# One-hot comparison and key weighing of a graph layer's sums in halves of four cells

**Profile.** One profiled execution on the slowest core, in us unless ns is written; L12 is line 12 of the kernel. 1 busy time (PEld: TensorE's weight loads), 2 busy tenths in 40 slices (PEclk: granted clock), 3 DMA queues, 4 the chain that ended last, 5 costly groups with the idle time before them and its releaser, 6 DMA issues. The chain is left out here.

```text
span 12505.4 us, 240162 instructions
## 1 busy us (share of the span) xinstructions
PE 9415.0 (75%) x58497; PEld 7573.8 (61%) x58498; DVE 5878.5 (47%) x12333; ACT 5846.0 (47%) x15502; POOL 5276.8 (42%) x5246
## 2 busy tenths in 40 slices
PE   5888888888887999896666666666657777777777
PEld 5877887788785777564444444444445455555555
DVE  6666666666665777212333333333343333333333
ACT  5666666666664444102444444444443333333334
POOL 5555565555550000000444444444414445555554
PEclk8999999999998999897888888888878888888988
DMA  3111111111111222453222222222211111111111
GB/s 104 36 35 35 34 35 34 35 35 35 34 32 55 113 113 113 150 191 123 77 76 76 76 75 76 77 76 76 76 51 51 46 48 50 48 49 49 50 49 51
DMA packets 466279, 827.25 MB, mean 66 GB/s; under 512 B 160873, under 2 KB 333102, under 8 KB 446127
## 3 DMA queue, kind: packets, MB, share of 16 engines
q0 software_dynamic: 193536, 455.41, 12.6%
q1 hardware_dynamic: 272430, 368.67, 8.5%
HBM read 672.16 MB, written 151.40 MB: 66 GB/s over the span
## 5 line engine op out<-in xcount | busy, mean ns | idle before, releaser
L1688 POOL DMA_INDIRECT x<-table,p_gidx x1632 | 1542.6, 945 | 3574.4 <-ACT p_gidx L1725 3159.6
L630 POOL DMA_INDIRECT g_G<-table,g_runs x1776 | 2008.0, 1131 | 1475.9 <-ACT g_Gw L729 1015.6
L2189 POOL DMA_INDIRECT c_G<-table,c_gidx x1632 | 1540.1, 944 | 1510.9 <-ACT c_gidx L2243 977.7
L1769 PE MATMUL p_ps_pre<-own,p_lhs 128*128 x3264 | 1039.5, 474 | 1125.7 <-DMA p_lhs<-in_edge_dram 1041.8
L784 PE MATMUL g_ps_rev<-g_hrow,g_AT 128*128 128x129 f32 x7252 | 1142.9, 297 | 591.0 <-ACT g_AT L750 488.4
L1769 PEld LDWEIGHTS p_ps_pre<-own,p_lhs 128*128 128x128 f32 x3264 | 734.2, 236 | 1316.7 <-issue 1199.8
L784 PEld LDWEIGHTS g_ps_rev<-g_hrow,g_AT 128*128 128x128 f32 x7252 | 965.0, 203 | 674.3 <-ACT g_AT L750 535.2
L773 PE MATMUL g_ps_cell<-g_kw,g_loh 128*128 128x98 f32 x9472 | 1273.6, 280 | 27.6 <-DVE g_kw L689 27.6
L773 PEld LDWEIGHTS g_ps_cell<-g_kw,g_loh 128*128 128x128 f32 x9472 | 1208.5, 200 | 28.0 <-DVE g_kw L689 28.0
L2253 ACT ACTIVATE c_pos<-c_ps_lin,c_b 128x512 f32<-128x512 f32 x408 | 280.4, 687 | 1882.7 <-PE c_ps_lin L2276 1100.7
L2276 PE MATMUL c_ps_lin<-c_ed,c_w 128*128 128x512 f32 x816 | 561.9, 777 | 754.1 <-DMA c_ed<-in_edge_dram 637.8
(11 more groups left out here) (346 smaller groups left out, 18070.2 us busy)
## 6 DMA issues: line engine op xcount, KB each, us to landing
adj_save<-a_A SPq DMA_DIRECT2D x74, 1568.0 KB, 5.1
a_A<-adj_save SPq DMA_DIRECT2D x74, 1568.0 KB, 6.6
c_ed<-in_edge_dram SPq DMA_DIRECT2D x1632, 25.0 KB
g_G<-table,g_runs POOLq DMA_INDIRECT x1776
x<-table,p_gidx POOLq DMA_INDIRECT x1632
p_lhs<-in_edge_dram SPq DMA_DIRECT2D x1632, 16.0 KB
c_G<-table,c_gidx POOLq DMA_INDIRECT x1632
table<-m_rows SPq DMA_DIRECT2D x17, 384.0 KB, 2.5
```

The costliest lines, as they stand in the source:

```text
L630: g.indirect_dma_start(G[:, e % GR, q, 0:D], None, table, bass.IndirectOffsetOnAxis(ap=runs[:, n % 2, 0, RQ * e + q:RQ * e + q + 1], axis= ...
L1688: g.indirect_dma_start(G[:, H * b + q, :], None, table2, bass.IndirectOffsetOnAxis(ap=gidx[:, b, q:q + 1], axis=0)).then_inc(gathered[b], 16)
L1769: last = pe.matmul(ps_pre[b % 2 * 2 + q // 2][:, q % 2 * 2 * D:(q % 2 + 1) * 2 * D], lhs[:, b, q, :], own[:, bass.ds(bucket[q], 1), :].rea ...
L2189: g.indirect_dma_start(G[:, H * b + q, :], None, table, bass.IndirectOffsetOnAxis(ap=gidx[:, b, q:q + 1], axis=0)).then_inc(gathered[b], 16)
```

**Timings so far.**

| | before |
|---|---|
| time, median of 3 executions | 12481.87 us (12414.53 to 12503.81) |
| the profiled execution's own time | 12507.1 us |
| its span | 12505.4 us |
| TensorE matmul busy | 9415.0 us (75%) |
| VectorE busy | 5878.5 us (47%) |
| ScalarE busy | 5846.0 us (47%) |
| GpSimd busy | 5276.8 us (42%) |

**Computes.**

```python
def _weighted_mean_agg(ft, w, src, dst, n_nodes):      # n_nodes 6250, 200000 edges, ft 6250 x 128
    m = ft[src] * w[:, None]
    msum = jax.ops.segment_sum(m, dst, num_segments=n_nodes)
    wsum = jax.ops.segment_sum(w, dst, num_segments=n_nodes)
    ...
neigh1 = _weighted_mean_agg(feat, w, src, dst, n)
neigh2 = _weighted_mean_agg(feat, w, dst, src, n)
```

**Change tried.** The comparison of low numbers and the weighing of keys are each issued as two instructions of four cells instead of one of eight. The comparison of keys stays one instruction, and `oh_ready` rises after the last of the four.

```diff
-                            v.tensor_tensor(loh[:, b % NOH0, :, :], lo_tab[:, cells].unsqueeze(2).to_broadcast([P, CP, P]),
-                                            iota.unsqueeze(1).to_broadcast([P, CP, P]), ALU.is_equal)
+                            for u in range(2):
+                                half = bass.ds(c * CP + u * CQ, CQ)
+                                v.tensor_tensor(loh[:, b % NOH0, u * CQ:(u + 1) * CQ, :], lo_tab[:, half].unsqueeze(2).to_broadcast([P, CQ, P]),
+                                                iota.unsqueeze(1).to_broadcast([P, CQ, P]), ALU.is_equal)
                             v.wait_ge(koh_made, c + 1)
-                            v.tensor_tensor(kw[:, b % NOH0, :, :].rearrange("p (u r) k -> p u r k", u=2),
-                                            koh[:, b % 2, :, :, :].rearrange("p u k r -> p u r k"),
-                                            w_tab[:, cells].rearrange("p (u r) -> p u r", u=2).unsqueeze(3).to_broadcast([P, 2, CQ, KEYS]),
-                                            ALU.mult).then_inc(oh_ready, 1)
+                            for u in range(2):
+                                half = bass.ds(c * CP + u * CQ, CQ)
+                                last = v.tensor_tensor(kw[:, b % NOH0, u * CQ:(u + 1) * CQ, :], koh[:, b % 2, u, :, :].rearrange("p k r -> p r k"),
+                                                       w_tab[:, half].unsqueeze(2).to_broadcast([P, CQ, KEYS]), ALU.mult)
+                            last.then_inc(oh_ready, 1)
```

**Forecast.** TensorE with its ScalarE handshake was taken to bound the stage of layer 1's sums; an eighth to a quarter of 71 to 178 us added VectorE work gave 12,482 + 20 = 12,502 us, range 12,435 to 12,590 us, 8 times in 10.

**Effect.** Run time went up by 2.0%.

| | before | changed |
|---|---|---|
| time, median | 12481.29 us (12414.53 to 12503.81, 10 runs) | 12736.31 us (12681.82 to 12784.12, 10 runs) |
| the profiled execution's own time | 12507.1 us | 12699.37 us |
| its span | 12505.4 us | 12697.6 us |

The changed kernel is slower: ratio 1.0205, 95% interval 1.0183 to 1.0227, or 255 us.

What follows compares the result with a forecast made beforehand.

Steps and rivals of the forecast that it cites:

- The price on VectorE: One-hot calls of layer 1's sums: two added VectorE instructions, about 148 ns fixed each, lengthen a call by 0.12 to 0.30 us.
- The stage, put at 3,700 us: The stage of layer 1's sums, where the change acts: about 3,700 us of the span, 592 calls of the one-hot code.
- That nothing is removed: One-hot code: the same elements are compared and multiplied, and one increment still comes after the last instruction.
- an eighth to a quarter of the added work reaches the end, about 20 us: Layer 1's sums: of 71 to 178 us added VectorE work, this share delays the end, through later reverse additions holding TensorE.
- the upper bound of the work: Layer 1's sums: 178 us, the top of the 71 to 178 us of added VectorE work.
- VectorE's 2.4 us of idle time a call: Layer 1's sums: idle VectorE set against the added work, (500 - 305) / 80 from the 500 us read.
- the prediction's mechanism: Layer 1's sums: reverse additions behind the one-hots come later and can hold TensorE; that wait was 4 us in 500.
- The rival named: Later additions hold backward matmuls in most calls; all 0.30 us of 592 calls arrives, about 12,660 us; slower by over 1%: 10%.

**Why the prediction was wrong.**

The prediction was 12,502 us, 12,435 to 12,590 us, with 87% for a change of under 1%; measured were 12,736 us, 2.05% more than before (1.83% to 2.27%).

*The price on VectorE was right.* The forecast was that two more instructions in each of 592 calls lengthen a call by 0.12 to 0.30 us. Measured in sequence it is 0.14 us in the median (2.59 to 2.73 us) and 0.19 us in the mean, because about half of the fixed part of an instruction overlaps the next; busy time rises by 153 and 156 ns for the two splits, against the 148 ns read off as fixed. The Trainium skill, "VectorE: DVE Perf Modes", section "The TRN2 errata", states a fixed cost per VectorE instruction that reads SBUF; by the busy times this trace agrees. (The stage, put at 3,700 us, was 3,574 us long; nothing in the sum used that.)

*That nothing is removed was right.* One signal still rises after the last instruction, and the cell matmuls still have next to no idle time in front of them (0.8 us in 500).

*The failed step is "an eighth to a quarter of the added work reaches the end, about 20 us".* The stage grew by 250 us, more than the 110 us (592 x 0.19) that VectorE's sequence grew by, and more than the 178 us that was the upper bound of the work. No share of the added work can give that, and the share itself rested on no row. The step took VectorE's 2.4 us of idle time a call as room to absorb a delay, and TensorE's own work with its handshake with ScalarE as the bound. But a good part of the stage is waiting for something else. With the row gathers of the forward sums left out of the kernel before, the stage falls from 3,574 to 2,830 us, and only then does TensorE's own work bound it, busy 97% of the time. With the gathers, ScalarE and VectorE wait for matmuls whose completion comes late. While GpSimd has issued gathers one after another for over 3 us, 59% of TensorE's groups (a group is the matmuls behind one semaphore signal) signal more than 0.5 us after the recorded end of their last matmul; of those with GpSimd idle or just begun, none do (all in the kernel before). The trace of the kernel before had a sign of it: ahead of ScalarE's two copies 72 us of 500 are waits that the profile puts down to no instruction ("remote"), and the prediction did not reckon with them.

*The main cause.* The gathers that GpSimd issues make a small delay on VectorE cost several times its length. With the gathers left out of both kernels the change costs 49 us of the stage (2,830 to 2,880 us), against 250 us with them. So about 50 us are VectorE's longer calls, of the size that the prediction's mechanism gives (TensorE waits 11.4 us in 500 for VectorE's addition, 4.2 without the change), and about 200 us appear only where GpSimd issues gathers. What grows with them in the traces is TensorE's lateness: 41% of all its groups signal late in the changed kernel and 32% before, 91% and 59% of those that fall into a long run of gathers, and the mean lateness rises from 0.81 to 1.00 us. That this added lateness is all of the 200 us is argued and not shown; 74 of the 250 us stand in the traces as longer busy time of TensorE. When SyncE issues plain loads of the same size to the same tiles in place of the gathers, the kernel takes 0.942 of its time and no completion is late: it is the issuing of the gathers, not the bytes that they move.

*The rival named* was that the later additions hold the backward matmuls in most calls, 12,660 us. The measured time lies above it. With the addition moved ahead of the weighing in the changed kernel only 46 us came back (12,670 against 12,716 us on one chip; 95 us in the stages of the two traces), so on that chip it accounts for these and not for the rest of the 250. On another chip the same kernel had taken 1.0039 of the kernel before, not 1.0163 as here; the changed kernel was not run there, so how much came back on that chip is not known. What TensorE waits for the addition in the changed kernel is 9.8 us in 500, against 4.0 before.

*Instruction supply* is at most a small part. VectorE's loop grew from 340 to 404 instructions and fetches one more 8 KB block a turn, and in the trace it stalls 0.5 to 0.8 us between the two low-number comparisons once a turn of 104 us. But the comparison split alone, with a body of 372 instructions, no additional block and no such stall, already costs 1.87%. With the changed body and no gathers, everything together costs those 49 us; and a body of 372 instructions without more work costs 0.16% (-0.04% to 0.37%).

*What stays open.* Each of the two splits alone lengthens a call by the same 0.07 us, yet the comparison alone costs 1.87% and the weighing alone 1.00%, and both together 2.05% on other chips. This is not explained. TensorE's mean lateness goes in the same order for the two (1.01 and 0.89 us, with 0.83 us in a kernel without the splits on that chip), but not everywhere: with both splits and the addition moved it was 0.83 us there as well, and the stage took 3,783 us against 3,699. It speaks for a pattern in time in which calls and gathers meet, and no run here sets that pattern alone. Nor is it shown why TensorE's completions come late. In one case that recurs in the kernel before five groups, of some 2.8 us of matmul time by the records, all signal within 0.3 us, 5.1 to 7.0 us late, so it may be the signal and not the product that is held. The Trainium skill, "SBUF — State Buffer", section "Who interferes with whom", says that TensorE never waits on another engine at SBUF's ports. No run here shows what holds the completions, so none tests that; what stands beside GpSimd's gathers is measured, 744 us of the stage, by whatever path.

**What to carry to other kernels.**

Idle time counts as slack only when its cause is known. Where waits are put down to "remote", or an engine starts several us after the record of the instruction that it needed, the stage is bound by something that the busy shares do not show, and a small change of timing can cost several times its own length (here 0.42 us a call for 0.14 to 0.19 us). Where GpSimd issues long runs of gathers beside a chain of short matmuls and copies, first count how late the matmuls' semaphores rise. Here taking the issuing off GpSimd was worth 6%, with fixed rows in place of the listed ones; that marks what is at stake, and no kernel with the right rows was tried. And a ratio from one chip is to be repeated beside its rival before a theory rests on it.

**What the runs showed of the hardware.**

- TensorE's completions came up to 7 us late while GpSimd issued gathers one after another (each mostly 0.94 to 1.7 us, 0.30 us apart), those of ScalarE and VectorE never (0.01 us). Without the gathers no group of some 3,270 was late, and none of some 3,250 with SyncE issuing loads of the same bytes.
- The granted clock was 0.93 with the gathers and 1.00 without (2000 to 2500 us). One case from the kernel before: TensorE fell idle at 2197.39 us, the clock went down to 1.2 GHz from 2199.8 to 2203.2 us, and the backward group that TensorE began at 2200.32 us, after 2.93 us of idling, took 1.66 us; at full clock such a group took 0.86 us (2204.55 us).
- VectorE's loop of 340 or 404 instructions idles 2.1 to 2.7 us at each branch back, every 98 or 104 us, while 8 KB blocks of instructions are fetched.
- Splitting a VectorE instruction of 784 to 1,024 elements in two added 153 to 156 ns to its busy time and 0.07 us to the time in sequence.
